# SiLU of the gate tiles read from PSUM, with the expert units and what surrounds them moved by up to two steps

**Trace summary.** How to read it: one execution, slowest core, us unless ns; L and a number is a source line. 1 busy time by engine, 2 the same in 40 slices (tenths; PEclk the granted TensorE clock), 3 DMA queues, 4 the chain that set the end, 5 groups by cost and what they waited for, 6 DMA issues and landing times. The chain is left out here.

```text
span 2542.3 us, 41619 instructions
## 1 busy us (share of the span) xinstructions
PE 2121.4 (83%) x12906; PEld 1573.5 (62%) x12906; DVE 1882.2 (74%) x2557; ACT 1944.0 (76%) x3638; POOL 1971.4 (78%) x1394
## 2 busy tenths in 40 slices
PE   6787767988889888888888888888888898888994
PEld 3555545666666666666666566666666676667762
DVE  3999987887877787776877788777777778785211
ACT  6888866887887878888787978878788887776342
POOL 4999988777988779886889769887798878894312
PEclk8898788998999989998999989999899989999996
DMA  5444435665566656566566655665566666665762
GB/s 174 165 159 162 152 119 192 206 211 174 190 222 201 191 194 207 182 215 181 190 205 210 195 184 185 220 212 179 188 209 201 209 197 195 201 203 170 217 198 67
DMA packets 325644, 478.42 MB, mean 188 GB/s; under 512 B 32024, under 2 KB 207408, under 8 KB 325424
## 3 DMA queue, kind: packets, MB, share of 16 engines
q1 hardware_dynamic: 317232, 458.97, 56.7%
q0 software_dynamic: 8192, 16.79, 2.1%
HBM read 445.82 MB, written 29.83 MB: 187 GB/s over the span
## 5 line engine op out<-in xcount | busy, mean ns | idle before, releaser
L1102 POOL TENSOR_TENSOR state<-state,rows_bc 128x1024 f32<-128x1024 f32 x512 | 1204.5, 2360 | 122.0 <-DVE last L1291 107.2
L663 PE MATMUL y_acc<-ident,state 128*128 128x128 f32 x4096 | 572.2, 286 | 125.2 <-POOL state L1102 124.7
L663 PEld LDWEIGHTS y_acc<-ident,state 128*128 128x128 f32 x4096 | 489.9, 148 | 179.7 <-POOL state L1102 152.9
L1283 DVE TENSOR_TENSOR_SCAN state<-decay,last,drive 128x512 f32<-128x512 f32 x400 | 501.5, 1274 | 108.0 <-ACT decay L852 52.6
L1283 DVE TENSOR_TENSOR_SCAN state<-decay,drive 128x512 f32<-128x512 f32 x400 | 477.7, 1215 | 90.1 <-ACT decay L852 74.0
L1091 POOL TENSOR_TENSOR drive<-dtu,rows_bc 128x512 f32<-128x512 f32 x288 | 367.8, 1277 | 74.8 <-DMA rows_bc<-bc_rows 70.4
L805 PE MATMUL scratch<-xsT,w 128*128 128x128 f32 x2704 | 403.1, 293 | 0.0
L805 PEld LDWEIGHTS scratch<-xsT,w 128*128 128x128 f32 x2704 | 337.6, 196 | 88.5 <-issue 88.5
L840 ACT ACTIVATE decay<-dt,a_neg 128x512 f32<-128x512 f32 x512 | 361.4, 713 | 20.3 <-POOL dt L1109 19.2
L1260 DVE TENSOR_TENSOR drive<-dtu,rows_bc 128x512 f32<-128x512 f32 x512 | 348.9, 681 | 3.2 <-DMA rows_bc<-bc_rows 0.3
L696 PE MATMUL scratch<-xnT,in_u 128*128 128x512 f32 x512 | 270.4, 677 | 58.5 <-DVE place L1345 32.6
(11 more groups left out here) (153 smaller groups left out, 2981.8 us busy)
## 6 DMA issues: line engine op xcount, KB each, us to landing
rows_bc<-bc_rows SPq DMA_DIRECT2D x512, 512.0 KB, 4.4
w<-in_W SPq DMA_DIRECT2D x522, 256.0 KB
xs<-x_sorted SPq DMA_DIRECT2D x184, 64.0 KB, 3.9
y_sorted<-ys SPq DMA_DIRECT2D x88, 128.0 KB, 3.9
rows_bc<-in_W SPq DMA_DIRECT2D x30, 256.0 KB
xn<-in_x SPq DMA_DIRECT2D x8, 512.0 KB, 7.7
res<-in_x SPq DMA_DIRECT2D x8, 512.0 KB, 6.3
out<-x SPq DMA_DIRECT2D x8, 512.0 KB, 5.2
```

Of the source, the lines that this page charges most:

```text
L663: mm = pe.matmul(y_acc[:, i, h * P:(h + 1) * P], state[:, k % 4, h, i * P:(i + 1) * P], ident[:], start=False, stop=(n == N - 1), is_trans ...
L1102: pool.tensor_tensor(state[:, k % 4], state[:, k % 4], rows_bc[:, row(q, k), 1:2, :].to_broadcast([P, NH, CH]), ALU.mult).then_inc(product ...
L1283: dve.tensor_tensor_scan(state[:, k % 4, h, :], decay, drive, last[:, n, h:h + 1] if s % NC else 0.0, ALU.mult, ALU.add).then_inc(scan_rea ...
```

**Timings so far.**

- median of 3 runs: 2544.52 us (2544.18 to 2546.12)
- profiled execution: 2544.19 us, span 2542.3 us
- mean granted clock of TensorE: 0.921
- PE busy: 2121.4 us (83%)
- ACT busy: 1944.0 us (76%)
- POOL busy: 1971.4 us (78%)
- DVE busy: 1882.2 us (74%)

**Reference program.**

```python
dA = jnp.exp(dt[..., None] * A)
dBu = dt[..., None] * Bm[:, :, None, :] * u[..., None]
h = dA_t * h + dBu_t                      # scan over the 1024 rows, both directions
y = jnp.einsum('bdn,bn->bd', h, C_t)
...
h = jnp.einsum('td,edh->eth', xf, W0) + b0[:, None, :]
g = jax.nn.silu(jnp.einsum('td,edh->eth', xf, W1) + b1[:, None, :])
y = jnp.einsum('eth,ehd->etd', h * g, W2) + b2[:, None, :]
out = jnp.einsum('te,etd->td', combine, y)
```

**Change tried.** A gate tile is no longer copied to SBUF and turned there in pairs: SiLU reads each tile in its PSUM bank and writes the product's operand. Both g tiles of a unit are made in its first step, and SiLU stands one step later, behind the decays. The unit starts move from steps 4, 9 and 15 of a segment to 5, 10 and 15; the `out` tile, the mid norm, the routing, the first scatters and the gathers move by one or two steps, and a unit's store by up to one. VectorE waits for the bank's release instead of a semaphore of its own.

```diff
--- before.py
+++ after.py
@@ -46,18 +46,18 @@
 PLAIN = tuple(n for n in range(N) if n not in TURNED)
 
 
-FINISH = {2: ("turn", 0), 3: ("turn", 1), 5: ("out", 0)}
+FINISH = {2: ("turn", 0), 3: ("turn", 1), 6: ("out", 0)}
 PREPARE = {0: ("u", 1), 3: ("z", 0), 4: ("z", 1), 8: ("xdbl", 0), 10: ("dt", 0), 11: ("dt", 1)}
 GATE, SESSION, ROWS_OUT, SOFT, SUM, SKIP, ODD = 1, 6, 10, 12, 13, 13, 14
 B_TURN, DTU_TURN = 9, 15
 EARLY_U = 14
 NEXT_TURN = {29: 0, 30: 1, 45: 2, 46: 3}
-ROUTE = {12: ("best", 0), 13: ("comb", 0)}
-ROUTE_TILES = {10: [("x1T", 0), ("x1T", 1)], 11: [("logits", 0)], 13: [("rank", 0)]}
-WEIGH = {46: 0, 50: 1, 54: 2, 58: 3}
+ROUTE = {13: ("best", 0), 14: ("comb", 0)}
+ROUTE_TILES = {11: [("x1T", 0), ("x1T", 1)], 12: [("logits", 0)], 14: [("rank", 0)]}
+WEIGH = {48: 0, 50: 1, 56: 2, 58: 3}
 MIX = {51: 0, 58: 1}
 NORMS = {
-    6: [("stats", -1, 1)], 7: [("spread", -1, "mid")], 8: [("root", -1, "mid"), ("newton", -1, "mid")], 9: [("apply", -1, 1)],
+    7: [("stats", -1, 1)], 8: [("spread", -1, "mid")], 9: [("root", -1, "mid"), ("newton", -1, "mid")], 10: [("apply", -1, 1)],
     59: [("stats", 2, 0), ("stats", -2, 2)], 60: [("spread", 0, "ends")], 61: [("root", 0, "ends")],
     62: [("newton", 0, "ends")], 63: [("apply", -2, 2)], 2: [("apply", 1, 0)],
 }
@@ -72,11 +72,11 @@
     return table
 
 
-SCATTER = spread_out(16, 17, 18, 18, 20, 20, 22, 22, 24, 24, 26, 26, 28, 28, 30, 30)
-GATHER = spread_out(41, 42, 42, 44, 44, 46, 46, 48, 50, 50, 52, 52, 54, 54, 56, 56)
-SP_EVENTS = {1: ("store", -3), 12: ("res_load", 0), 52: ("xn_load", 2)}
-UNIT_STARTS = (36, 41, 47, 52, 57, 63, 68, 73, 79, 84, 89, 95)
-AROUND = (32,) + UNIT_STARTS + (100,)
+SCATTER = spread_out(17, 18, 18, 19, 20, 20, 22, 22, 24, 24, 26, 26, 28, 28, 30, 30)
+GATHER = spread_out(43, 44, 44, 45, 46, 46, 47, 48, 50, 50, 52, 52, 54, 54, 56, 56)
+SP_EVENTS = {1: ("store", -3), 13: ("res_load", 0), 52: ("xn_load", 2)}
+UNIT_STARTS = (37, 42, 47, 53, 58, 63, 69, 74, 79, 85, 90, 95)
+AROUND = (33,) + UNIT_STARTS + (100,)
 
 
 def start_of(u):
@@ -96,13 +96,13 @@
 for u in range(-1, UNITS + 1):
     ffn_at(start_of(u) + 2, "fold", u, 0)
 for u in range(UNITS):
-    ffn_at(start_of(u) + 2, "silu", u)
-    ffn_at(start_of(u + 1) + 4, "y_store", u)
+    ffn_at(start_of(u) + 1, "silu", u)
+    ffn_at(start_of(u + 1) + 3, "y_store", u)
     for j in range(2):
         if 2 * u + j < TILES:
             ffn_at(start_of(u - 2) + 3 + j if u > 1 else start_of(-1) - 1 + 2 * u + j, "xs_load", 2 * u + j)
             ffn_at(start_of(u - 1) - 1 + j, "tile_load", 2 * u + j)
-            ffn_at(start_of(u) + j, "g", 2 * u + j, 0)
+            ffn_at(start_of(u), "g", 2 * u + j, 0)
             ffn_at(start_of(u) + 3 + j, "h", 2 * u + j, 0)
 
 SCRATCH_TILES = ("u", "z", "xdbl", "dt", "turn", "out", "xnT", "x1T", "logits", "rank", "fold", "g", "h", "bT", "dT", "drv", "mix")
@@ -156,7 +156,7 @@
     following = ((seg + 1) // NSEG, (seg + 1) % NSEG)
     back = 0 if k else 1
     left = [(t, t[1] - back, back) for t in tiles_at((k - 1) % STEPS) if t[0] != "drv"]
-    evacs = [("evac", off, t, back) for t, off, back in left if t[0] not in BY_VECTOR]
+    evacs = [("evac", off, t, back) for t, off, back in left if t[0] not in BY_VECTOR and t[0] != "g"]
     takes = [("take", off, t, back) for t, off, back in left if t[0] in BY_VECTOR]
     decays = [("decay0", *at(k + 2))] + evacs
     if (k + 1) % N in PLAIN:
@@ -460,7 +460,6 @@
         xs_loaded = [sem(f"xs_loaded_{i}") for i in range(RING)]
         w_loaded = [sem(f"w_loaded_{i}") for i in range(W_RING + ROWS)]
         y_stored = [sem(f"y_stored_{i}") for i in range(2)]
-        g_ready = sem("g_ready")
         raw_loaded, raw_ready, raw_copied, cut_ready, rest_cut, half_ready, low_cut, bias_stored, zeroed = (
             sem(n) for n in ("raw_loaded", "raw_ready", "raw_copied", "cut_ready", "rest_cut", "half_ready", "low_cut", "bias_stored", "zeroed"))
         consts_ready = sem("consts_ready")
@@ -904,10 +903,13 @@
 
             def silu(q, u):
 
-                n = len(tiles_in(u))
                 for i in tiles_in(u):
-                    bank_wait(act, TILE_AT["g", q, i])
-                act.activation(g_act[:, 0:n], g_act[:, 0:n], ACT.Silu).then_inc(g_ready, 1)
+                    nth, prior = TILE_AT["g", q, i], tile_before(q, i)
+                    if ("h", *prior) in TILE_AT:
+                        bank_wait(act, TILE_AT["h", *prior])
+                    act.wait_ge(scratch_ready, nth + 1)
+                    ins = act.activation(g_act[:, i % 2, :], scratch[:, nth % BANKS, :], ACT.Silu)
+                    ins.then_inc(scratch_free[nth % BANKS], 1)
 
             def z_silu(b, off, s):
 
@@ -988,11 +990,6 @@
                 elif name == "logits":
                     act.activation(logits[:], bank[:, 0:BLK * E].rearrange("p (i e) -> p i e", i=BLK),
                                    ACT.Copy).then_inc(left, 1)
-                elif name == "g":
-                    before = tile_before(q, s)
-                    if ("h", *before) in TILE_AT:
-                        bank_wait(act, TILE_AT["h", *before])
-                    act.activation(g_act[:, s % 2, :], bank, ACT.Copy).then_inc(left, 1)
                 elif name == "fold":
                     if s > 0:
                         n = len(tiles_in(s - 1))
@@ -1298,7 +1295,7 @@
 
             def hidden(nth, q, i):
 
-                dve.wait_ge(g_ready, q * UNITS + i // 2 + 1)
+                bank_wait(dve, TILE_AT["g", q, i])
                 before = tile_before(q, i)
                 if ("h", *before) in TILE_AT:
                     dve.wait_ge(scratch_ready, TILE_AT["fold", before[0], before[1] // 2 + 1] + 1)
```

**Effect.** Change in run time: -3.6%.

The changed kernel takes 2457.94 us (median of 4, 2451.3 to 2463.26) against 2545.25 us before: a ratio of 0.9643, 95% interval 0.9617 to 0.967. That is 87 us, or 3.6%, faster. The forecast was 2512 us, in a range of 2478 to 2545; the direction was right and the gain was more than twice the one forecast. The profiled execution took 2451.3 us, with a span of 2449.6 us.

The account below looks back on a forecast made before the run. The prediction took waits between in-order queues, with no engine full, to bound the loop. From 2545.25 us it took off 30 us in the loop and 3 us in the tail: 2512 us, range 2478 to 2545.

Parts of the forecast that it names:

- Net, ACT loses about 91.5 us of work: ScalarE, whole kernel: 184 copies (109.5 us) and 96 paired SiLUs (93.1 + 5.0) go, 184 one-tile SiLUs (116.1 us) come.
- the wait for g moves behind both decays: ScalarE in the loop: its 78.6 us wait per 1200 us for gate tiles no longer stands before the next step's decay.
- A fifth of the scans' wait for decays, 30 us: Loop with scans: of VectorE's wait for decays, 148 us over some 2100 us, a fifth goes, 30 us as an estimate.
- no engine is full in the loop: Loop, about 450 to 2250 us: waits between in-order queues set the end; PE is busy 260.91 of 300 us, ACT 242.51.
- A few us in the tail: Tail, which PE fills (48.60 of 50 us busy): one step saved for the last unit, 3 us.
- The strongest way to the other side, a PE queue held up by four tiles in one step: Step 10, one ring: PE falls 0.7 us behind in each of 32 segments, about 2567 us; slower by over 0.2%: 0.15.

**Why the prediction was right in direction and wrong in size.**

**The main cause.** The kernel gained 87 us because ScalarE is away from the decays, which VectorE's scans need, for a shorter time around each SiLU. That stretch, from the end of what ScalarE did before a unit's gate instructions to the end of the table load that brings the exponentials back, is now 4.62 us on average; with the copies and the paired SiLU put back in the same place, all else kept, it is 6.29 us and the kernel takes 2547.03 us, ratio 1.0009 (0.9989 to 1.0029) to the one before: the whole gain is gone. With that the scans' wait for decays goes from 74.6 back to 148.0 us in the whole span. Two things shortened the stretch. ScalarE has 92.0 us less to do, all of it in the gate instructions; and the wait for the second gate tile, which stood bare behind the first copy, now passes under the 1.28 us table load and the first SiLU. Each was put back by itself. A spare activation of 1.05 us next to SiLU brought the time to 2501.7 us, and making the table load wait for the second tile brought it to 2500.93 us (with 19.1 us of work for the waiting instruction in that). Both together took 2577.17 us. The copies' own path over SBUF is not the cause: with them put back, VectorE never waited for a SiLU. Two limits stand beside this. The held load lengthens the stretch by 1.15 us, more than the 0.59 us of idle time per SiLU that the copies brought, and it also keeps TensorE waiting for the banks (28.2 us against 1.3), so its 43 us are not the price of the hidden wait alone.

**"Net, ACT loses about 91.5 us of work": right, with luck.** It lost 92.0 us (1944.0 to 1852.0). The prediction priced SiLU at 0.631 us each, 116.1 us in all; it took 0.596, and the group 103.4 us, so the same sum with the measured price is 104.2 us (109.5 + 98.1 - 103.4). The engine's total fell by less than this sum of groups. In part a group counts time in which two instructions overlap: in the run with the copies put back, a copy began at 1344.22 us and the decay before it ended at 1344.29.

**New slots, and "the wait for g moves behind both decays": a small share.** The new slots with the old gate code took 2540.16 us, ratio 0.9966: about 8 us. With the copies behind the decays in place of in front of them the time was 2547.03 us, so the place itself gave nothing. The prediction's picture was that a copy's wait for the gate tiles is passed on to the scans through the decay just behind it. Moving the copies did take 24.8 us off the scans' wait for decays (172.8 to 148.0), but the time did not fall with it.

**A fifth of the scans' wait for decays, 30 us: the term that was mis-sized.** The part of the kernel with scans gave 88.3 us. The prediction put the wait at 148 us and took a fifth of it, without a reason for the fifth. The wait was the right place to look: it was 129.7 us in the whole span and fell by 55.1 us, to 74.6, over two fifths of it. Even that understates what the new gate code does. With the new slots and the old gate code the scans waited 172.8 us, so the code took 98.2 us off this wait and 82 us off the time. What the fifth missed is where ScalarE's work stands: the runs fit a lead of the decays that is used up around each SiLU. The prediction read that no engine is full in the loop, and there ScalarE was 81% busy, but the average hides two kinds of steps: 101.1 us of spare work next to SiLU cost 44 us, and 100.4 us of the same work in steps 3, 8 and 14 cost 7 us. In the program's table decays are made two steps ahead at most, and a SiLU with its two table loads kept ScalarE from them for 4.62 us on average. ScalarE's own wait for gate tiles fell by 61 us per 1200 us (78.6 to 17.4); the prediction counted it only as an origin of the other wait, and whether it adds anything beyond that is not separated.

**A few us in the tail: right.** From VectorE's last drive to the end the profiled executions took 229.9 us before and 225.5 us after, 4.4 us for the 3 us forecast.

**The strongest way to the other side, a PE queue held up by four tiles in one step: it did not decide.** The prediction feared 22 us more. PE does wait longer for a scan at the bias matmul that begins a gate tile (61.1 us in the whole span after, 16.3 before), as it said, but PE did 9.5 us more work in 300 us of loop, and the slots on their own were not slower.

**What a rule about the busiest engine would have said.** The Trainium skill, page "Perfetto Trace Analysis", section "Identifying Performance Opportunities", advises to optimize the engine with the highest occupancy first, and does not take the matmuls' busy share for TensorE. Of the other three, GpSimd was busiest here (78%; ScalarE 76%, VectorE 74%), and 92 us off ScalarE gave 87 us. Nor did ScalarE's busy share tell what its work is worth: about 100 us of spare work cost 44 us in one place and 7 us in another. No run took work off GpSimd, so whether the rule's own choice would have given more is not known. The Trainium skill, page "ScalarE activation tables: per-element evaluation and per-set limits", section "What a function is on this engine", gives 1283 ns for a table load and the same cost for an instruction whichever table it reads. The traces agree with both (81 loads of 1283 ns; copy and SiLU 596 ns each).

**What stays open.** The price of a us of stretch was 0.39 and 0.47 us at lengths of 5.77 and 5.59 us and 0.56 and 0.59 at 6.29 and 6.72 us; that fits a lead of two steps being used up, but no run varied that lead. In the old slots a paired SiLU cut to 32 of 512 columns, 74 us less work, gave only about 23 us; the wait for the gate tiles stayed bare there (215.4 us). How much of the rest is the slots and how much the hidden wait was not separated, and the new gate code was not run in the old slots. The new slots with the old code took 8 us less time although the scans waited 43.1 us longer for decays (129.7 to 172.8), and VectorE's wait for TensorE's sums fell by 41.5 us (75.7 to 34.2); why the slots trade the one for the other was not tested.

**What to carry to other kernels.**

Price an engine's work by the stretch in which it stands and not by the engine's average: find the longest time that the engine is away from what the others wait for, and compare it with the lead that the buffers give. Work and waits in such a stretch counted about alike here (0.47 and 0.39 us per us), so a wait that can pass under a table load is worth about as much as an instruction of its length removed. A pass that only copies out of PSUM ahead of a pointwise function on the same engine can go whenever the function reads the bank itself at the same cost and the bank ring can stand it.

**What the runs showed that was not expected.**

A table load can take over a wait meant for the activation behind it, and of several waits it did not take the one that is first in the source: with the wait for the second tile written first, the load still began right after the first tile (1068.36 us), and the activation took the other wait. It needed a real instruction of 0.20 us in front of the load to hold it.

The price of the stretch was more than additive: 43 us for making the table load wait, 44 us for the spare work next to SiLU, 119 us for both.
